# RWKV-style attention and FFN on eight cores: gate over denominator on GpSimd, products in PSUM, mixes moved to the output projection

### What does this kernel compute?

```python
x = x + 0.5 * ffn(layernorm(x))
x = x + attn(layernorm(x))
x = x + 0.5 * ffn(layernorm(x))
...
def ffn(x):            # x_prev: x one token earlier
    r = sigmoid((mu_r * x + (1 - mu_r) * x_prev) @ W_r)
    k = (mu_k * x + (1 - mu_k) * x_prev) @ W_k
    return r * (square(relu(k)) @ W_v)
...
def attn(x):
    k = (x * mix_k + x_prev * (1 - mix_k)) @ Wk.T
    v = (x * mix_v + x_prev * (1 - mix_v)) @ Wv.T
    r = sigmoid((x * mix_r + x_prev * (1 - mix_r)) @ Wr.T)
    return (r * wkv(k, v)) @ Wo.T
...
def step(carry, kv):   # scanned over the 2048 tokens, 16 heads of 64 channels
    sa, sb = carry
    kt, vt = kv
    eu = exp(u + kt)
    num = sa + eu * vt
    den = sb + maximum(eu.sum(-1, keepdims=True), 1e-06)
    ek = exp(kt)
    return (ew * sa + ek * vt, ew * sb + ek.sum(-1, keepdims=True)), num / den
```

### Which lines change?

In the v and r stage the order of the chunks becomes r0, r1, v0, r2, v1, ..., r7, v6, v7. ScalarE writes tanh(r/2) to SBUF, into the room of the phase's k input, four chunks at a time, and GpSimd adds one and multiplies by the reciprocal of the denominator, which is now kept in SBUF. VectorE keeps product and numerator in PSUM, in the bank of v, and makes the gate with one multiplication of that bank with GpSimd's tile. The denominator's chain stands ahead of the first product. The eight mixes of the next phase's k input move from this stage into the output projection; of the eight mixes that stood there, four stay, behind the last statistics, and four go to the next phase's k stage. ScalarE's products for these mixes move in the same way. GpSimd's program is now ordered by phase. The room of the mixed inputs is handed out in another turn.

```diff
@@ -62,6 +62,19 @@
     return sum(n_fill(q) for q in range(p))
 
 
+def vr_fill():
+
+    order = ["r0", "r1"]
+    for j in range(8):
+        order.append(f"v{j}")
+        if j < 6:
+            order.append(f"r{j + 2}")
+    return order
+
+
+VR = vr_fill()
+
+
 def from_load(p):
 
     return p % 6 < 2
...
@@ -150,8 +162,24 @@
     def rtile(p, t):
         return R[seq_of(p)][:, C * t:C * (t + 1)]
 
+    def slot_no(p, m):
+        return (mix_no(p) + m + attn_no(p)) % 3
+
     def xslot(p, m):
-        return X[(mix_no(p) + m) % 3][:].rearrange("p (cc t) -> p cc t", cc=8)
+        return X[slot_no(p, m)][:].rearrange("p (cc t) -> p cc t", cc=8)
+
+    def gate(p, j):
+
+        o = BLK * (j % 4)
+        return X[slot_no(p, 0)][:].bitcast(F32)[:, o:o + BLK]
+
+    rden = ztm[0][:].bitcast(F32)
+
+    def vbank(p, j):
+        return bank(fill_no(p) + 8 + VR.index(f"v{j}"))
+
+    def rbank(p, j):
+        return bank(fill_no(p) + 8 + VR.index(f"r{j}"))
 
 
     sW = {n: sem("w_" + n) for n in WNAMES}
...
@@ -201,8 +230,9 @@
             fi, ai = ffn_no(p), attn_no(p)
             out += [(aK, 8 * p + j + 1) for j in range(8)]
             if is_attn(p):
-                for j in range(8):
-                    out += [(vEv, 8 * ai + j + 1), (vG, 8 * ai + j + 1)]
+                for name in VR:
+                    j = int(name[1])
+                    out.append((vG if name[0] == "v" else aTa, 8 * ai + j + 1))
                 for t in range(4):
                     out += [(vR, 4 * p + t + 1)] * 2
             else:
...
@@ -306,15 +339,18 @@
             weight_ready(p, "wvt")
             weight_ready(p, "wrt")
             weight_ready(p, "wot")
-            for j in range(8):
-                chunk(p, 1, "wvt", j, f0 + 2 * j).then_inc(sAv, 1)
-                if j == 0:
+            for i, name in enumerate(VR):
+                j = int(name[1])
+                if name[0] == "v":
+                    chunk(p, 1, "wvt", j, f0 + i).then_inc(sAv, 1)
+                else:
+                    chunk(p, 2, "wrt", j, f0 + i).then_inc(sAr, 1)
+                if i == 0:
                     t_.wait_ge(vE, 7 * (ai + 1))
                     if ai > 0:
-                        t_.wait_ge(vNr, 8 * ai)
+                        t_.wait_ge(vDs, 4 * ai)
                     t_.matmul(D[:], two[:], S[:, 0:BLK], start=True,
                               stop=True).then_inc(sDm, 1)
-                chunk(p, 2, "wrt", j, f0 + 2 * j + 1).then_inc(sAr, 1)
             for t in range(4):
                 c = slice(128 * t, 128 * (t + 1))
                 token_tile(f0 + 16 + 2 * t, lambda cc: gj(cc)[:, c], "wot",
...
@@ -366,12 +402,18 @@
                                    omu_ap(p, m, cc), x, ALU.mult,
                                    ALU.add).then_inc(vX, 1)
 
+        def late_mixes(p):
+
+            return p > 0 and is_attn(p - 1)
+
         def ffn(p):
             fi, q, nx = ffn_no(p), p + 1, p + 2
             f0 = fill_no(p) + 8
             for j in range(8):
                 v.wait_ge(aK, 8 * p + j + 1)
                 v.tensor_mul(ka(j), ka(j), ka(j)).then_inc(vKa, 1)
+                if late_mixes(p) and j < 4:
+                    mix(p, 1, 4 + j)
                 if j == 4 and from_load(q) and q > 1 and q < NPH:
                     stats(q, 3)
             for cc in range(8):
...
@@ -405,65 +447,66 @@
                 v.wait_ge(aK, 8 * p + j + 1)
                 if j == 1:
                     if ai > 0:
-                        v.wait_ge(vNr, 8 * ai)
+                        v.wait_ge(vNu, 8 * ai)
                     v.tensor_add(es_, ek(0), ek(1)).then_inc(vE, 1)
                 if j > 1:
                     v.wait_ge(vE, 7 * ai + j - 1)
                     v.tensor_add(es_, es_, ek(j)).then_inc(vE, 1)
                 mix(p, 2, j)
-
-            def gate(j):
-                v.wait_ge(vNr, 8 * ai + j + 1)
-                v.wait_ge(aTa, 8 * ai + j + 1)
-                v.scalar_tensor_tensor(gj(j), bank(f0 + 2 * j + 1), 1.0, ek(j),
-                                       ALU.add, ALU.mult).then_inc(vG, 1)
+                if late_mixes(p) and j < 4:
+                    mix(p, 1, 4 + j)
+
+
+            cb = scar[s][:, 8:9]
+            v.wait_ge(sDm, ai + 1)
+            v.tensor_copy(S[:, 0:1], cb)
+            v.tensor_tensor_scan(sy, ewb, D[:], cb, ALU.mult,
+                                 ALU.add).then_inc(vDs, 1)
+            v.tensor_scalar(rden, D[:], eu, 2e-6, ALU.mult,
+                            ALU.max).then_inc(vDs, 1)
+            v.wait_ge(vDs, 4 * ai + 2)
+            v.tensor_copy(cb, S[:, BLK:BLK + 1])
+            v.tensor_add(rden, rden, sx).then_inc(vDs, 1)
+            v.wait_ge(vDs, 4 * ai + 3)
+            v.reciprocal(rden, rden).then_inc(vDs, 1)
+
+            def gated(j):
+                v.wait_ge(gQ, 8 * ai + j + 1)
+                v.wait_ge(vNu, 8 * ai + j + 1)
+                v.tensor_mul(gj(j), vbank(p, j), gate(p, j)).then_inc(vG, 1)
 
             for j in range(8):
+                n = vbank(p, j)
                 v.wait_ge(sAv, 8 * ai + j + 1)
-                if j == 0:
-                    v.wait_ge(vE, 7 * ai + 7)
-                v.tensor_mul(ek(j), ek(j), bank(f0 + 2 * j)).then_inc(vEv, 1)
-                if j == 0:
-
-                    cb = scar[s][:, 8:9]
-                    v.wait_ge(sDm, ai + 1)
-                    v.tensor_copy(S[:, 0:1], cb)
-                    v.tensor_tensor_scan(sy, ewb, D[:], cb, ALU.mult,
-                                         ALU.add).then_inc(vDs, 1)
-                    mix(q, 0, j)
-                    v.wait_ge(vDs, 4 * ai + 1)
-                    v.tensor_scalar(D[:], D[:], eu, 2e-6, ALU.mult,
-                                    ALU.max).then_inc(vDs, 1)
-                    v.tensor_copy(cb, S[:, BLK:BLK + 1])
-                    v.wait_ge(vDs, 4 * ai + 2)
-                    v.tensor_add(D[:], D[:], sx).then_inc(vDs, 1)
-                    v.wait_ge(vDs, 4 * ai + 3)
-                    v.reciprocal(D[:], D[:]).then_inc(vDs, 1)
-                    v.wait_ge(vDs, 4 * ai + 4)
-                else:
-                    mix(q, 0, j)
+                v.tensor_mul(n, ek(j), n).then_inc(vEv, 1)
+                if j > 0:
                     v.wait_ge(vNu, 8 * ai + j)
                 cj = scar[s][:, j:j + 1]
                 v.tensor_copy(S[:, 0:1], cj)
                 v.wait_ge(vEv, 8 * ai + j + 1)
-                v.tensor_tensor_scan(sy, ewb, ek(j), cj, ALU.mult,
+                v.tensor_tensor_scan(sy, ewb, n, cj, ALU.mult,
                                      ALU.add).then_inc(vSc, 1)
                 if j > 0:
-                    gate(j - 1)
+                    gated(j - 1)
                 v.wait_ge(vSc, 8 * ai + j + 1)
                 v.tensor_copy(cj, S[:, BLK:BLK + 1])
-                v.scalar_tensor_tensor(ek(j), ek(j), eu, sx, ALU.mult,
+                v.scalar_tensor_tensor(n, n, eu, sx, ALU.mult,
                                        ALU.add).then_inc(vNu, 1)
-                v.wait_ge(vNu, 8 * ai + j + 1)
-                v.tensor_mul(ek(j), ek(j), D[:]).then_inc(vNr, 1)
-            gate(7)
-            for t in range(4):
-                mix(q, 1, 2 * t)
+            gated(7)
+            mix(q, 0, 0)
+            mix(q, 0, 1)
+            for t in range(4):
                 v.wait_ge(sO, 4 * ai + t + 1)
                 v.tensor_add(rtile(p, t), rtile(p, t),
                              banks(f0 + 16 + 2 * t)).then_inc(vR, 1)
-                mix(q, 1, 2 * t + 1)
-                stats(nx, t)
+                if t < 3:
+                    mix(q, 0, 2 * t + 2)
+                    mix(q, 0, 2 * t + 3)
+                if t > 0:
+                    stats(nx, t - 1)
+            stats(nx, 3)
+            for cc in range(4):
+                mix(q, 1, cc)
 
         for p in range(2):
             for t in range(4):
...
@@ -578,14 +624,19 @@
                 mu_z(p, 2, j)
                 after_k(p, j)
             for j in range(8):
-                mu_z(q, 0, j)
                 s_.wait_ge(sAr, 8 * ai + j + 1)
-                r = bank(f0 + 9 + 2 * j)
-                s_.activation(r, r, AF.Tanh, scale=0.5).then_inc(aTa, 1)
+                if j >= 4:
+                    s_.wait_ge(vG, 8 * ai + j - 3)
+                s_.activation(gate(p, j), rbank(p, j), AF.Tanh,
+                              scale=0.5).then_inc(aTa, 1)
             for cc in range(8):
+                mu_z(q, 0, cc)
+            for cc in range(4):
                 mu_z(q, 1, cc)
             norm(nx, 0)
             norm(nx, 1)
+            for cc in range(4, 8):
+                mu_z(q, 1, cc)
 
         for t in range(4):
             norm(0, t)
...
@@ -620,6 +674,24 @@
             g.tensor_scalar(r[:, 1:2], m[:, 0:1], -1.0, r[:, 0:1], ALU.mult,
                             ALU.mult).then_inc(gR, 1)
 
+        for p in range(2):
+            for t in range(4):
+                rstd(p, t)
```

(39 more changed lines are left out.)

### Where does the old version spend its time?

One profiled execution on the slowest core, in us unless ns is written; L12 is line 12 of the kernel. 1 busy time (PEld: TensorE's weight loads), 2 busy tenths in 40 slices (PEclk: granted clock), 3 DMA queues, 4 the chain that ended last, 5 costly groups with the idle time before them and its releaser, 6 DMA issues.

```text
span 1430.4 us, 19171 instructions; the slowest of 8 cores (1421.7 to 1430.4 us)
## 1 busy us (share of the span) xinstructions
PE 1212.1 (85%) x5904; PEld 551.9 (39%) x5904; DVE 1008.2 (70%) x1579; ACT 696.1 (49%) x1012; POOL 118.8 (8%) x299
## 2 busy tenths in 40 slices
PE   0008998787999998887999998897999999797998
PEld 0003443333444444343444444342444444243443
DVE  0016588989565768989666768989667667989653
ACT  0118564352665565353655565262555666353441
POOL 1001110100011100000111100010110001010100
PEclk9999999999999999998999999898999999899999
DMA  9990000000123000000023000000032000000011
GB/s 158 184 189 1 1 1 1 1 1 1 45 78 114 1 1 1 0 1 1 17 102 118 1 1 1 1 1 1 1 118 106 14 1 1 0 1 1 1 60 59
DMA packets 10754, 49.58 MB, mean 35 GB/s; under 512 B 1440, under 2 KB 1568, under 8 KB 9760
## 3 DMA queue, kind: packets, MB, share of 16 engines
q1 hardware_dynamic: 9648, 33.68, 6.7%
q0 software_dynamic: 1008, 14.68, 6.2%
HBM read 46.26 MB, written 16.78 MB: 44 GB/s over the span
## 4 chain that ended last, share of the span: by engine, by line
PE 59%; DVE 19%; issue 9%; ACT 4%; DMA 4%; another core or an unknown queue 3%; POOL 1%; DVEq 1%; SPq 0%; ACTq 0%; POOLq 0%
PE G L273 19%; PE G L275 19%; PE G L260 18%; DVE S L449 5%; DMA R<-x 3%; DVE E L455 3%; DVE E L425 3%; PE Tp L244 3%; ACT ztm L497 2%; DVE D L441 2%; ACT X L527 1%; ACT E L551 1%; DVE small L353 1%; DVE small L454 1%
## 5 line engine op out<-in xcount | busy, mean ns | idle before, releaser
L365 DVE SCALAR_TENSOR_TENSOR X<-zfm,small,X 128x512 bf16<-128x512 bf16 x448 | 323.4, 744 | 29.7 <-ACT X L527 29.3
L527 ACT ACTIVATE X<-zfm,sml_s 128x512 bf16<-128x512 bf16 x448 | 293.1, 711 | 0.2 <-issue 0.2
L260 PE MATMUL G<-X,fwkt_s 128*128 128x512 bf16 x1024 | 235.3, 382 | 29.5 <-DVE X L365 29.0
L497 ACT ACTIVATE ztm<-R,small 128x1024 bf16<-128x1024 f32 x96 | 118.8, 1237 | 234.1 <-POOL small L620 234.1
L273 PE MATMUL G<-fwrt_s,X 128*128 128x512 bf16 x512 | 194.0, 379 | 0.1
L273 PE MATMUL G<-fwvt_s,E 128*128 128x512 bf16 x512 | 194.0, 379 | 0.0
L275 PE MATMUL G<-fwvt_s,E 128*128 128x512 bf16 x512 | 194.0, 379 | 0.0
L275 PE MATMUL G<-fwrt_s,X 128*128 128x512 bf16 x512 | 194.0, 379 | 0.0
L260 PE MATMUL G<-X,wrt_s 128*128 128x512 bf16 x512 | 131.7, 404 | 46.4 <-DVE E L418 46.4
L260 PEld LDWEIGHTS G<-X,fwkt_s 128*128 128x128 bf16 x1024 | 98.5, 98 | 143.5 <-issue 35.1
L382 DVE SCALAR_TENSOR_TENSOR E<-E,G 128x1024 f32<-128x1024 f32 x64 | 78.1, 1220 | 103.1 <-PE G L275 103.0
(11 more groups left out here) (55 smaller groups left out, 1272.4 us busy)
## 6 DMA issues: line engine op xcount, KB each, us to landing
R<-x SPq DMA_DIRECT2D x32, 512.0 KB, 3.7
out<-R SPq DMA_DIRECT2D x32, 512.0 KB, 2.7
fwkt_s<-fwkt POOLq DMA_DIRECT2D x1, 2048.0 KB, 17.5
fwrt_s<-fwrt POOLq DMA_DIRECT2D x1, 2048.0 KB, 31.1
fwvt_s<-fwvt POOLq DMA_DIRECT2D x1, 2048.0 KB, 44.7
wkt_s<-wkt POOLq DMA_DIRECT2D x1, 2048.0 KB, 58.4
wvt_s<-wvt POOLq DMA_DIRECT2D x1, 2048.0 KB, 72.1
wrt_s<-wrt POOLq DMA_DIRECT2D x1, 2048.0 KB, 85.7
```

The costliest lines, as they stand in the source:

```text
L260: last = t_.matmul(bank(f), w3[name][:, cc, 128 * j:128 * (j + 1)], x[:, cc, :], start=cc == 0, stop=cc == 7)
L365: v.scalar_tensor_tensor(x, z3[seq_of(p)][:, cc, 0:BLK], omu_ap(p, m, cc), x, ALU.mult, ALU.add).then_inc(vX, 1)
L497: s_.activation(ztm[n % 2][:], rtile(p, t), AF.Identity, bias=rn[n % 4][:, 1:2], scale=rn[n % 4][:, 0:1]).then_inc(aN, 1)
L527: s_.activation(xslot(p, m)[:, cc, :], z3[seq_of(p)][:, cc, 1:BLK + 1], AF.Identity, scale=mu_ap(p, m, cc)).then_inc(aM, 1)
```

### How long did it take before?

| what | before |
|---|---|
| time, median of 3 runs | 1432.16 us |
| profiled execution, its own time | 1431.89 us |
| its span on the slowest core | 1430.4 us |
| TensorE matmul busy | 1212.1 us (85%) |
| VectorE busy | 1008.2 us (70%) |
| ScalarE busy | 696.1 us (49%) |
| GpSimd busy | 118.8 us (8%) |
| TensorE's waits for the gate of VectorE (L418): v and r matmuls, output projection | 46.4 us and 38.9 us |
| mean granted TensorE clock of the slowest core | 0.972 |

### What did the forecast say?

VectorE's 4.60 us step was taken to set the pace in attention's v and r stage; 1432 - 72 (earlier last gates) + 20 (lost in k stages) = 1380 us. Forecast 1382 us, between 1350 and 1425 us.

### What happened to the run time?

The kernel now needs 4.0% less time.

The changed kernel takes 1375.66 us (median of 4 runs, 1374.4 to 1377.52) against 1432.16 us for the kernel before, 56.5 us less; the ratio is 0.960, with a 95% interval of 0.9576 to 0.9624. The profiled execution took 1376.64 us with a span of 1375.0 us. VectorE's busy time fell from 1008.2 to 966.5 us, GpSimd's rose from 118.8 to 297.2 us.

What follows compares the result with a forecast made beforehand.

Steps and rivals of the forecast that it cites:

- The two operations: Attention's v and r stage: mix (744 ns) and product with the reciprocal (687 ns) leave VectorE's step, 4.60 to about 3.3 us.
- The gain per phase: Attention phases: eight shorter steps save about 10 us, the last gate comes about 9 us sooner, 72 us over eight.
- the prediction's own sum: Whole kernel: 1432 - 72 + 20 = 1380 us, while the stated forecast was 1382 us.
- the chain would start no earlier: Attention's v and r stage: the denominator's own chain of operations stays and starts no earlier; no gain counted.
- What is given back: Next k stage: ScalarE's normalisations and four products run perhaps 6 us into it; 4 us lost in attention, 1 in FFN, 20 total.
- The slow stretch behind the last gate: Output projection: the slow-clock stretch behind TensorE's wait, matmuls of 0.58 us and more, stays.
- the strongest way to a loss: Attention's v and r stage: if GpSimd's pair of passes takes 4.6 us, nothing is won and 20 us remain, 1452 us.

### Why was the prediction right?

The change made the kernel 56.5 us faster, 1375.7 us against 1432.2, because VectorE's step in the v and r stage of attention, which sets when that stage ends, fell from 4.60 to 3.29 us. Eight steps in each of eight phases are 84 us, and the v and r stages with the output projections became 77.6 us shorter. Some 20 us of it were given back in the k stages that follow.

- **The two operations.** The prediction said that the mix and the division leave VectorE's step and that it would take about 3.3 us. It took 3.29 us: less 0.66 us for the mix, 0.61 for the division and 0.18 for the wait in front of the division, plus 0.13 for the scan, which now waits for its product. That both set the time was shown. With one operation of the mix's size put back (one input in PSUM) the step was 3.95 us and the kernel took 1414.5 us, 38.9 more; with division and addition back on VectorE the step was 4.09 us and the kernel took 1427.8 us, 52.2 more. The two prices, less the scan's 64 x 0.13 us, come to 83 us, where the shorter step makes 84.
- **Luck in the step.** The prediction took off the full durations, 744 and 687 ns, where the operation behind starts after 0.66 and 0.61 us, and it left out the 0.18 us wait in front of the division. The two errors cancel almost exactly.
- **The gain per phase** was put at 9 us, 72 in all, after 10 us for the eight steps. The v and r stage and the output projection gave 77.6 us, 9.7 a phase. These 5.6 us are most of what separates 1382 us, or the 1380 to which the prediction's own sum came, from 1376. In the first attention phase the way from the end of the reciprocal to the last gate became 9.6 us shorter, less than eight times 1.31 us because the first product and its mix had stood ahead of the reciprocal before; and the reciprocal began 0.6 us earlier in the stage, since a mix that stood in the denominator's chain had left it; the prediction said that the chain would start no earlier.
- **What is given back** was put at 20 us, by ScalarE's starting some 6 us late in the next k stage: 4 us in each of four attention phases and 1 us in each of four FFN phases. ScalarE started 6.7 us late, and these k stages grew by 3.8 and 1.5 us each, 20.3 us over all k stages. With ScalarE's last four products put ahead of its normalisations it started 4.2 us late and the kernel took 1364.0 us.
- **The slow stretch behind the last gate** was said to stay, and it stayed: the rest of the projection took 13.83 us before and 13.89 us after, at granted clock 0.78 in both.
- **GpSimd** was named as the strongest way to a loss: at 4.6 us a pair nothing would be won. The pair took 2.87 us, and in the first attention phase GpSimd was done with the last at 252.2 us where VectorE needed it at 256.6.
- **What the prediction did not see: the place.** It priced no gain for keeping product and numerator in PSUM, and took the durations of VectorE's operations as they were with GpSimd nearly idle. That they held is luck of the prediction: they only hold because of that place. With the products in SBUF, all else as changed, the kernel took 1414.2 us, 38.5 more: scan and gate were held up beside GpSimd, 1643 and 939 ns instead of 1281 and 670. The Trainium skill, on the page "SBUF — State Buffer", section "Who interferes with whom", says that a VectorE instruction with two SBUF inputs contends with a GpSimd instruction that reads SBUF, and that one with at most one SBUF input, outside VectorE's two-port performance modes, does not. These runs agree with the Trainium skill for the scan and the gate, but the numerator, with two such inputs, stayed at 740 ns.
- **The order** was also given nothing, and it is worth 10.5 us: with v ahead of r again the kernel took 1386.2 us. The first v chunk then occupies the first bank of the ring, which comes free only at the first gate, and TensorE stood still for 3.4 us in every phase. Where its granted clock fell behind that wait, stage and projection took some 50.6 us a phase on the slowest core; in the one phase where it did not fall they took 47.8 us, no longer than in the changed kernel (47.8 to 49.8). So the price is that of the lower clock, which the expectation of no change before that run had left out.

Place and order do not add up with the two operations to the whole: they are conditions under which the short step holds, and each was undone with the others in place.

### What carries over to other kernels?

Find the engine whose step sets the stage, and count the step from one product to the next in the timeline, dependences included: here the difference of 1.31 us, times 64 steps, is 84 us of the gain, before what the next stage takes back. Count by the start of the operation behind, not by durations, which overlap. Before work goes to GpSimd, see that the operations VectorE keeps beside it read at most one input from SBUF; here that alone was worth 38.5 us, where the whole change won 56.5. Then look at what the moved work delays one stage later: the reordering of ScalarE's products, which adds no work, gave another 11.7 us.

### What was not expected of the hardware?

- A VectorE operation with two inputs in SBUF lasted up to 1684 ns instead of 726 ns beside GpSimd; with one input in PSUM all 64 lay between 723 and 728 ns. GpSimd's own addition was held as well, 2283 ns instead of 1490. Not every such operation is held: the numerator with both inputs in SBUF stayed at 740 ns, and why is not shown.
- On GpSimd the pass with one input (add one, 128x512 float32) took 1490 ns, the multiplication of two tiles only 1269 ns.
- TensorE's clock behind a wait was not the same each time. In the changed kernel TensorE made only four matmuls after 252.4 us, until the last gate released it at 257.48; then its matmuls went at the lower of its two levels, 1.2 GHz, for part of the projection (granted clock 0.50 up to 263.40, 0.78 over the 13.89 us). In the run with v first it worked until 1.8 us before it was released, and the same work took 10.94 us at 2.4 GHz. In that run it also stood for 3.37 us in the middle of the stage, with the clock at 0.53 behind it in the first phase and at 1.00 in the last; in the kernel before, a stand of 3.12 us left it at 1.00.
